# Edge sums of a graph layer: attention work spread over two turns, arrivals counted in twos, buffers freed in fours, two steps in one PSUM bank

**Profiler page.** The page is one execution under the profiler, slowest core; times in us unless marked ns, Lnnn a source line. Parts: engine busy times, 40 slices in busy tenths (PEclk is TensorE's granted clock), DMA queues, the critical chain, the costliest instruction groups (busy, mean ns, idle before and its releaser), DMA issues. The chain is left out here.

```text
span 3310.1 us, 45225 instructions
## 1 busy us (share of the span) xinstructions
PE 2368.1 (72%) x10847; PEld 1766.1 (53%) x10847; DVE 1748.6 (53%) x4268; ACT 620.5 (19%) x1318; POOL 1974.4 (60%) x2107
## 2 busy tenths in 40 slices
PE   3366776766767768466666666666669499999998
PEld 2244444444444446244444444444448399999997
DVE  6144444444444456244454455545556666676666
ACT  2000000000000005000010001111006444444443
POOL 1666666666666653666666667666644155555554
PEclk9677788788788889667767777777789599999999
DMA  6333333333333322445444445454432455555551
GB/s 174 112 93 89 92 92 92 91 91 91 88 91 91 91 76 86 123 131 148 133 147 149 133 146 149 146 148 145 142 88 68 173 179 148 147 150 149 148 150 20
DMA packets 177902, 397.25 MB, mean 120 GB/s; under 512 B 42393, under 2 KB 96570, under 8 KB 169514
## 3 DMA queue, kind: packets, MB, share of 16 engines
q0 software_dynamic: 96800, 233.29, 26.9%
q1 hardware_dynamic: 50926, 103.38, 8.7%
q10 hardware_dynamic: 30012, 58.67, 5.2%
HBM read 322.87 MB, written 75.01 MB: 120 GB/s over the span
## 5 line engine op out<-in xcount | busy, mean ns | idle before, releaser
L644 POOL DMA_INDIRECT rows<-rows_layer,srcs x1564 | 1544.1, 987 | 754.2 <-issue 393.7
L705 PE MATMUL l_bank<-rows,sel 128*128 x3332 | 1186.5, 487 | 667.7 <-SPq L660 251.8
L695 DVE TENSOR_TENSOR acc<-acc,l_bank 128x256 f32 x1666 | 699.5, 420 | 1225.2 <-remote 490.5
L705 PEld LDWEIGHTS l_bank<-rows,sel 128*128 128x128 f32 x3332 | 701.4, 234 | 1028.4 <-SPq L660 486.7
L1638 PE MATMUL ps_y<-whl,hhi 128*128 128x512 f32 x896 | 320.8, 398 | 0.0
L1594 POOL DMA_INDIRECT out<-ys,g_sum x112 | 180.3, 1610 | 201.2 <-DVE ys L1550 176.9
L673 DVE TENSOR_TENSOR sel<-iota_n,dloc 128x512 f32<-128x512 f32 x418 | 286.4, 686 | 20.1 <-issue 20.1
L1509 ACT ACTIVATE hr<-ffn_bank,vec 128x256 f32<-128x256 f32 x448 | 213.1, 476 | 376.4 <-PE ffn_bank L1450 329.5
L1448 PE MATMUL ffn_bank<-xh,whl 128*128 128x256 f32 x896 | 252.1, 281 | 2.4 <-DVE xl L1524 2.4
L1449 PE MATMUL ffn_bank<-xl,whl 128*128 128x256 f32 x896 | 252.0, 281 | 0.0
L1450 PE MATMUL ffn_bank<-xh,whl 128*128 128x256 f32 x896 | 251.9, 281 | 0.0
(11 more groups left out here) (273 smaller groups left out, 2217.3 us busy)
## 6 DMA issues: line engine op xcount, KB each, us to landing
whl<-w_hi SPq DMA_DIRECT2D x32, 1024.0 KB
whl<-w_lo SPq DMA_DIRECT2D x32, 1024.0 KB
rows<-rows_layer,srcs POOLq DMA_INDIRECT x1564
w_qkv<-wide ACTq DMA_DIRECT2D x49, 335.0 KB
w_hi<-whi ACTq DMA_DIRECT2D x49, 335.0 KB
w_lo<-wlo ACTq DMA_DIRECT2D x49, 335.0 KB
rows_layer<-acc SPq DMA_DIRECT2D x25, 256.0 KB, 2.1
rows_x<-acc SPq DMA_DIRECT2D x7, 910.0 KB
```

The costliest lines, as they stand in the source:

```text
L644: pool.indirect_dma_start(rows[:, (n + 1) % ROWS, :], None, table[layer], bass.IndirectOffsetOnAxis(ap=srcs[:, n:n + 1], axis=0)).then_inc ...
L695: v.tensor_tensor(to, to, step_bank(s), ALU.add).wait_op(sem(f"summed{layer}"), s + 1, "sem-ge").then_inc(sem(f"added{layer}"), 1)
L705: t.matmul(step_bank(s), sel[:, s % SELS, :], rows_flat[:, bass.ds(slot * D, D)], start=True, stop=True).wait_op(sem(f"here{layer}"), t.to ...
```

**Old kernel.**

| | before |
|---|---|
| time, median of 3 runs | 3318.93 us (3313.89 to 3322.36) |
| the profiled execution's time | 3311.94 us |
| its span | 3310.1 us |
| TensorE busy, share of the span | 2368.1 us, 72% |
| VectorE busy | 1748.6 us, 53% |
| ScalarE busy | 620.5 us, 19% |
| GpSimd busy | 1974.4 us, 60% |
| mean granted TensorE clock | 0.823 |

**Task.**

```python
def gcn_layer(x, src, dst, norm, W, b):
    msg = (x @ W)[src] * norm[:, None]
    return jax.ops.segment_sum(msg, dst, num_segments=N) + b
xn = layernorm(x)
h = elu(gcn_layer(xn, ..., W1, b1)); h = elu(gcn_layer(h, ..., W2, b2))
# linear attention over the same rows, 8 heads of 32
q, k = elu(xn @ Wq.T) + 1, elu(xn @ Wk.T) + 1
context = einsum('nd,ne->de', k, v)                 # per head
mix = (q @ context) / max(q . k.sum(rows), 1e-6) @ Wproj.T + bproj
x = x + h + mix
x = x + moe_ffn(layernorm(x))                        # 8 experts, the best 2 for each row
```

**Patch.** The sums of steps 2j and 2j+1 now stand in the two halves of one PSUM bank, so that the 4 banks hold 8 steps. VectorE waits for both sums of a pair before it adds the first, and TensorE waits once for each pair. Selection matrices are made further ahead (10 steps instead of 6, 16 buffers instead of 12). SyncE waits for two landings and then adds 2 to `here`, and gives buffers back 4 at a time; GpSimd waits at every fourth gather. Buffers m to m+3 are given back behind landing m+19, where one buffer m was given back behind landing m+16. In the first graph layer the q, k, v products move from step 3 to 8, VectorE's part from 8 to 14, and k times v from step 13 to step 5 of the next turn. In the second the denominators move from step 3 to 7 and VectorE's part from 5 to 12; the transpose of the scaled q, its product and the last additions move into the next turn. In the diff below, removed lines of pieces that only moved are left out from the second graph layer on.

```diff
--- before.py
+++ after.py
@@ -31,10 +31,12 @@
 PAIRS = -(-NT // 2)
 assert BLOCKS >= 2 * PAIRS + 2
 SG = -(-STEPS // P)
-ROWS, SELS, FOUR = 32, 12, 4
+ROWS, SELS, FOUR = 32, 16, 4
 LOADED = 4
 TURN = 16
-BEHIND, FREED_AT = 16, 8
+BEHIND, GROUP, FREED_AT = 16, 4, 4
+FREED = -(-(ET - ROWS) // GROUP) * GROUP
+assert ET % 2 == 0 and ROWS % GROUP == 0 and BEHIND % GROUP == 0 and BEHIND + 2 * GROUP <= ROWS
 assert ROWS > BEHIND and ROWS & (ROWS - 1) == 0 and PAD_DST + NT < 1 << 16 and BLOCKS * D < 1 << 16 and ET < 1 << 16
 HEADS, HD = 8, 32
 NX, HID = 8, 1024
@@ -62,9 +64,10 @@
 WEIGHTS_AT = 9
 LN_EPS = 1e-5
 DEN_MIN = 1e-6
-AHEAD = 6
 PSB = 4
-assert AHEAD >= PSB + 2 and SELS == 3 * FOUR and STEPS <= SG * P - FOUR
+SUMS = 2 * PSB
+AHEAD = SUMS + 2
+assert AHEAD % FOUR == 2 and SELS >= AHEAD + FOUR + 2 and SELS % FOUR == 0 and STEPS <= SG * P - FOUR
 
 
 def gps_layer(nc, x, src, dst, wqkv, wproj, bproj, gw1, gb1, gw2, gb2, wr, br, wide, vectors, out):
@@ -639,34 +642,36 @@
         def gathers(pool, layer, rows):
 
             for n in range(ET):
-                if n >= ROWS:
-                    pool.wait_ge(sem(f"freed{layer}"), n - ROWS + 1)
+                if n >= ROWS and n % GROUP == 0:
+                    pool.wait_ge(sem(f"freed{layer}"), n - ROWS + GROUP)
                 pool.indirect_dma_start(rows[:, (n + 1) % ROWS, :], None, table[layer],
                                         bass.IndirectOffsetOnAxis(ap=srcs[:, n:n + 1], axis=0)
                                         ).then_inc(sem(f"slot_{n % ROWS}"), 16)
 
-        def steps_until_free(n):
+        def steps_until_free(groups):
 
             _, regs = nc.values_load_multi_w_load_instructions(
-                words[2:3, n + 1:min(n + FREED_AT, ET - ROWS) + 1, 0], engines=(SP_ENGINE,), min_val=1, max_val=STEPS,
+                words[2:3, groups[0] + GROUP:groups[-1] + GROUP + 1:GROUP, 0], engines=(SP_ENGINE,), min_val=1, max_val=STEPS,
                 skip_runtime_bounds_check_because="the first step of the next tile of edges")
             return list(regs)
 
         def tiles_here(sp, layer):
 
             until = []
-            for n in range(ET):
-                sp.wait_ge(sem(f"slot_{n % ROWS}"), (n // ROWS + 1 + layer * -(-(ET - n % ROWS) // ROWS)) * 16)
-                sp.sem_inc(sem(f"here{layer}"), 1)
-                m = n - BEHIND
-                if 0 <= m < ET - ROWS:
-                    if m % FREED_AT == 0:
-                        until = steps_until_free(m)
-                    sp.wait_ge(sem(f"summed{layer}"), until[m % FREED_AT])
-                    sp.sem_inc(sem(f"freed{layer}"), 1)
+            for n in range(0, ET, 2):
+                for i in (n, n + 1):
+                    sp.wait_ge(sem(f"slot_{i % ROWS}"), (i // ROWS + 1 + layer * -(-(ET - i % ROWS) // ROWS)) * 16)
+                sp.sem_inc(sem(f"here{layer}"), 2)
+                m = n + 2 - BEHIND - GROUP
+                if m % GROUP == 0 and 0 <= m < FREED:
+                    g = m // GROUP
+                    if g % FREED_AT == 0:
+                        until = steps_until_free(range(m, min(m + FREED_AT * GROUP, FREED), GROUP))
+                    sp.wait_ge(sem(f"summed{layer}"), until[g % FREED_AT])
+                    sp.sem_inc(sem(f"freed{layer}"), GROUP)
 
         def step_bank(s):
-            return step_ps[s % PSB][:, 0:D]
+            return step_ps[s // 2 % PSB][:, s % 2 * D:(s % 2 + 1) * D]
 
         def four_selects(v, layer, s):
 
@@ -689,26 +694,30 @@
             return list(regs)
 
         def step_add(v, layer, s, block):
-            if s > 0:
-                v.wait_ge(sem(f"added{layer}"), s)
             to = acc[:, bass.ds(block, D)]
-            v.tensor_tensor(to, to, step_bank(s), ALU.add).wait_op(sem(f"summed{layer}"), s + 1, "sem-ge"
-                                                                   ).then_inc(sem(f"added{layer}"), 1)
+            if s % 2 == 0:
+                if s > 0:
+                    v.wait_ge(sem(f"added{layer}"), s)
+                v.tensor_tensor(to, to, step_bank(s), ALU.add).wait_op(
+                    sem(f"summed{layer}"), min(s + 2, STEPS), "sem-ge").then_inc(sem(f"added{layer}"), 1)
+            else:
+                v.tensor_tensor(to, to, step_bank(s), ALU.add).wait_op(
+                    sem(f"added{layer}"), s, "sem-ge").then_inc(sem(f"added{layer}"), 1)
 
         def step_sum(t, layer, s, here):
             slot = t.snap(here & (ROWS - 1))
             t.to_reg(slot)
-            if s < PSB:
+            if s < SUMS:
                 t.wait_ge(sem(f"selected{layer}"), s // FOUR + 1)
-            else:
-                t.wait_ge(sem(f"added{layer}"), s - PSB + 1)
+            elif s % 2 == 0:
+                t.wait_ge(sem(f"added{layer}"), s - SUMS + 2)
             t.matmul(step_bank(s), sel[:, s % SELS, :], rows_flat[:, bass.ds(slot * D, D)], start=True, stop=True
                      ).wait_op(sem(f"here{layer}"), t.to_reg(here), "sem-ge").then_inc(sem(f"summed{layer}"), 1)
 
         def vector_steps(v, layer, between):
 
             blocks = blocks_of(0)
-            for s in range(0, 2 * FOUR, FOUR):
+            for s in range(0, AHEAD + 2, FOUR):
                 four_selects(v, layer, s)
             for s in range(STEPS):
                 if s % LOADED == 1 and s + LOADED - 1 < STEPS:
@@ -781,7 +790,7 @@
                 def _(v):
                     def between(i, k):
                         is_first = i == 0
-                        if k == 8:
+                        if k == 14:
 
                             v.wait_ge(sem("m_exp"), i + 1)
                             v.tensor_scalar(eq[:, :], eq[:, :], 1.0, None, ALU.min).then_inc(sem("m_min"), 1)
@@ -811,6 +820,16 @@
                     t.matmul(ps_c[:, 0:D], zero[:, 0:P], zero[:, 0:D], start=True, stop=False, skip_group_check=True)
                     t.matmul(ps_k[:, 0:KC], zero[:, 0:P], zero[:, 0:KC], start=True, stop=False, skip_group_check=True)
 
+                    def context(i):
+                        t.wait_ge(sem("m_k"), i + 1)
+                        t.wait_ge(sem("m_v"), i + 1)
+                        for c in range(KC):
+                            t.matmul(ps_c[:, c * P:(c + 1) * P], vv[:, c * P:(c + 1) * P], qk[:, c * P:(c + 1) * P],
+                                     start=False, stop=False, skip_group_check=True)
+                            ins = t.matmul(ps_k[:, c:c + 1], qk[:, c * P:(c + 1) * P], valid[:, i:i + 1],
+                                           start=False, stop=False, skip_group_check=True)
+                        ins.then_inc(sem("m_kv"), 1)
+
                     def between(i, k):
                         is_first = i == 0
                         if k == 0:
@@ -820,7 +839,7 @@
                             for c in range(KC):
                                 ins = t.transpose(ps_t[:, c * P:(c + 1) * P], xc[:, c * P:(c + 1) * P], ident[:, :])
                             ins.then_inc(sem("m_xt_ps"), 1)
-                        if k == 3:
+                        if k == 8:
                             t.wait_ge(sem("m_xt"), i + 1)
                             if not is_first:
                                 t.wait_ge(sem("m_k"), i)
@@ -830,16 +849,10 @@
                                     ins = t.matmul(to[:, 0:n], xt[:, c, :], w_qkv[:, c, lo:lo + n],
                                                    start=(c == 0), stop=(c == KC - 1))
                             ins.then_inc(sem("m_qkv"), 1)
-                        if k == 13:
-                            t.wait_ge(sem("m_k"), i + 1)
-                            t.wait_ge(sem("m_v"), i + 1)
-                            for c in range(KC):
-                                t.matmul(ps_c[:, c * P:(c + 1) * P], vv[:, c * P:(c + 1) * P], qk[:, c * P:(c + 1) * P],
-                                         start=False, stop=False, skip_group_check=True)
-                                ins = t.matmul(ps_k[:, c:c + 1], qk[:, c * P:(c + 1) * P], valid[:, bass.ds(i, 1)],
-                                               start=False, stop=False, skip_group_check=True)
-                            ins.then_inc(sem("m_kv"), 1)
+                        if k == 5 and not is_first:
+                            context(i - 1)
                     tensor_steps(t, 0, between)
+                    context(NT - 1)
                     t.matmul(ps_c[:, 0:D], zero[:, 0:P], zero[:, 0:D], start=False, stop=True, skip_group_check=True)
                     t.matmul(ps_k[:, 0:KC], zero[:, 0:P], zero[:, 0:KC], start=False, stop=True, skip_group_check=True
                              ).then_inc(sem("m_closed"), 1)
@@ -1005,43 +1018,49 @@
...
+                    def weights(i):
+                        if i > 0:
+                            a.wait_ge(sem("w_lo"), i)
+                            for to, of in ((w_hi, whi), (w_lo, wlo)):
```

(82 more changed lines are left out.)

**Effect.** The edit saved 0.57% of the run time.

| | before | after |
|---|---|---|
| time, median | 3319.47 us (3311.69 to 3322.36, 8 runs) | 3299.36 us (3296.25 to 3301.4, 8 runs) |
| ratio, 95% interval | | 0.9943 (0.9932 to 0.9954) |
| span of the profiled execution | 3310.1 us | 3299.1 us |
| instructions in it | 45225 | 43225 |
| TensorE busy | 2368.1 us | 2218.5 us |

The kernel is faster, by 20 us (0.6%) and not by 110. Starts and ends of the gathers are read from the trace in order of time. The two paces account for 782 x 0.0095 + 782 x 0.0097 = 15 us. The two profiled spans differ by only 11 us: small shifts outside the gathers give 4 us back, and the profiled execution before (3311.94 us) was one of the quickest of its kernel.

A forecast was written before the change was run, and what follows sets the result against it. The prediction took gathers in both graph layers as held up by stopping sums, neither engine full. Of 250 us (125 a layer) it expected a little under half, about 110 us, giving 3210 us, range 3080 to 3330 us.

The forecast's parts named there:

- the 1.29 us a gather: Both graph layers: expected gather pace under load, mean gather 0.98 to 1.0 us plus 0.30 us of issue, against 1.45 us.
- gathers held up by sums that stop and start around the attention pieces: Both graph layers: neither GpSimd nor TensorE full, four steps of PSUM bridging the stops; GpSimd's buffer waits some 340 us.
- the 250 us: Both graph layers: gain if the gather pace fell from 1.45 to 1.29 us, 125 us a layer; about 110 us expected.
- GpSimd's free pace: First layer's gathers where GpSimd waits for nothing: starts 1.25 to 1.26 us apart.
- Eight steps of PSUM and later attention pieces: Graph layers: remove part of TensorE's stops, which comes back to GpSimd as earlier freed buffers; about 110 us expected.
- The rival, landings that take some 20 us: Both layers' buffer give-back, landing m+19 instead of m+16: 16 gathers cost 3.8 us more, near 3690 us; slower 0.22.
- The 6.96 us wait: GpSimd's wait ahead of the 33rd gather, 6.96 us, taken as a possible sign that landings take some 20 us.

**Why the prediction was wrong.**

The forecast was 3210 us, 3080 to 3330 us. The kernel took 3299.36 us, ratio 0.9943 (0.9932 to 0.9954): the direction and the range held, the size did not, 20 us instead of 110.

**Main cause of the measured outcome.** The graph layers are not held by stops of the sums around the attention; gathers and sums slow each other down through something that is neither data nor a wait of the kernel, and the change leaves that as it is. With gathers that waited for no sum, the first 200 were issued 1.26 to 1.28 us apart, and the later ones at a mean of 1.40 us. The sums of that kernel used nothing of the gathers, and still a step took 8.7 us beside them and 0.87 us after the last one. So the 1.29 us a gather that the forecast reckoned towards cannot be kept up, and gathers issued without pause slow the very sums that free their buffers. Two estimates of the most that both layers could win follow from that kernel: 1564 x (1.448 - 1.40) = 75 us, or 1564 x (1.448 - 1.367) = 126 us by the mean of its whole layer with the quick start in it; and there its sums were far from done. The change won 1564 x 0.0096 = 15 us of pace.

How this makes 1.448 us in the kernel before is an inference. That kernel is no steady stream at 1.40 us: of its 688 intervals between gathers (200 to 1200 us) 73% are under 1.3 us, and pauses and longer gathers make the rest. Nor do its sums move only in the pauses: 147 of 733 additions fall into the 66 intervals of over 1.75 us and the microsecond behind them, 167 us in all; that is 20% of the additions in 17% of the time.

**The step that failed** is "gathers held up by sums that stop and start around the attention pieces", and with it the 250 us that were to be had down to GpSimd's 1.29 us a gather, of which the forecast took 110. The attention is not what holds them. With the whole attention of the first layer left out, GpSimd still waited 138.2 of 1000 us for buffers (143.3 before), the pace went from 1.448 to 1.431 us, and the kernel took 3304.87 us where this picture wants 3195. A sign of it stood in the profile before: the two layers had the same pace, 1.448 us, with TensorE busy for 70% of the first and 63% of the second, and at 91 and 144 GB/s of DMA. Equal paces under unequal work hint at a limit outside that work. I had both numbers, as 1.45 and 1.45, and read them as two gaps to fill.

**GpSimd's free pace, 1.25 to 1.26 us, was read right and used wrongly.** It was read over the layer's first gathers, and gathers left alone keep it for about 200, then take 1.40 us in the mean. What runs out after 200 is not shown.

**Eight steps of PSUM and later attention pieces did remove stops**, as foreseen: TensorE's idle time ahead of the product with the context went from 42.6 us to nothing (1400 to 2300 us of the span). The idle time came back as longer waits between TensorE and VectorE: TensorE waited 281.4 us for additions, in 47 waits of up to 10.4 us (200 to 1200 us, 91.5 us before).

**The rival, landings that take some 20 us** so that a later give-back costs 16 gathers 3.8 us more, did not come. In the kernel before, SyncE waited 2.1 us in all for landings between 100 and 1200 us, and 605 us for sums; after the change 31.2 us and 870 us. A gather's last small packet started some 2.5 us after the gather, before and after. The 6.96 us wait that I took for a possible sign of slow landings was a wait for starved sums.

**Where the 20 us come from.** Counts in twos and fours alone gave 0.9974 (0.9964 to 0.9984), 3311.3 us; PSUM pairs, later attention pieces and more selection matrices alone gave 0.9974 (0.9964 to 0.9983), 3311.4 us. The parts add to the whole within their intervals. By which path the counts help is open: they spare SyncE 2000 of its 4458 instructions in the profiled execution, but no run isolates that, and with the counts alone the two paces together were no quicker (1.452 and 1.443 us), while the stretch between the last gather of the first layer and the first of the second was 93 us long and not 98. The other part had 1.443 us in both layers, 8 us in all, and gave back 5 us behind the last gather (863 instead of 858 us). Halving TensorE's step signals on top of the whole change gave nothing (0.9942).

**What stays open.** What gathers and sums share is not identified. Half the bytes (pace 1.452 us) and half the rows (1.460 us) did not speed up the kernel, so bytes and rows do not set its pace; each gather has 16 small DMA packets in every variant, but those were not varied. In the kernel cut apart it is not a queue of transfers, as packets follow their gather within 3.5 us, in this kernel as in the one before. The delay lies there between TensorE's finished sum and VectorE's start, 20 to 50 us, while TensorE mostly follows VectorE within 0.5 us; why is not shown. Every run here, the timed ones too, carries a record of span and clock, so no run shows whether the limit would be there without any recording. That is the nearest rival, and it is untested.

**What to carry to other kernels.**

When two stages with different work run at the same pace, look for a limit that they share before filling their idle time; leaving the suspected work out in one of them is the quickest test, and cutting producer and consumer apart shows which of them really holds the other. Idle time that ends on a partner engine is not proof that the partner is slow: here both got ten times quicker once a third was done, though they shared no data with it. A pace read from the first tens of operations may not last, so read it also a few hundred operations later.

**What the runs showed of the hardware.**

- Gathers issued without pause slowed the progress of TensorE and VectorE tenfold (8.7 against 0.87 us a step), though no data was shared and the DMA engines were a third busy (0.33). With gathers that do pause, half their bytes or half their rows changed the pace by 1% at most (1.452 and 1.460 against 1.448 us).
- Beside gathers without pause the kernel moves in a fixed beat: all 91 intervals between additions (200 to 1000 us) are within 0.02 us of a multiple of 0.70 us, half of the gathers' 1.40 us. The first additions of the kernel before, 4.90, 4.91, 5.60 and 6.29 us apart, are 7, 7, 8 and 9 such beats, with gathers 1.26 us apart. What beats is not shown.
- In the 800 us beside such gathers TensorE got through 580 instructions (290 weight loads, 290 matmuls) and GpSimd through 583 gathers, so about one for one; a step has four. That the one is rationed by the other is an estimate from these rows. With gathers that pause, the pace does not go by that number: 4572 instructions in 1000 us or, without the attention, 2976, at 1.448 and 1.431 us.
- The number of TensorE's semaphore increments was no cost here: halved, with VectorE's left as they are, the pace stayed (1.440 against 1.439 us).
- TensorE's busy time fell by 150 us, 6%, with the time almost unmoved. The q, k, v matmuls take 494 ns instead of 601, at the same count, though the granted clock of that stretch is no higher (0.79 against 0.81); that they stand in denser bursts now would fit. In the cut-apart kernel the granted clock is 0.51 in the starved stretch, close to the lower level of 1.2 GHz, and 1.00, 2.4 GHz, in the dense one. A shorter busy time of TensorE did not shorten the kernel in proportion: 150 us less of it came with 20 us less of time.
